# Front of a fused embedding, attention and feed-forward kernel: query matmuls, exponential of w's bias and order of loads

## The edit

Half of the queries (those of `hp` 0, four of eight matmul instructions of the trace) go between the key/value matmuls and the bias matmuls; the exponential of w's bias is made in two instructions, one for each token tile, and the second pair of averages waits for the second; SyncE waits for the landing of w's bias before it issues rows, xf, outw and the text loads, and the small load `shift` goes ahead of that wait.

```diff
             load(mask_sb[:, :, :], maskt, "loaded_mask")
-            load(pos_sb[:, :], pos, "loaded_text")
-            load(conv_sb[:, :, :], convw, "loaded_text")
+            load(shift_sb[:, :], shift_rows, "loaded_shift")
+            sp.wait_ge(s["loaded_wb"], 16)
             load(rows_sb[:, :, :], rows3, "loaded_rows")
             load(xf[:, :, :], x_flat, "loaded_xf")
             load(outw_sb[:, :, :], outw, "loaded_outw")
+            load(pos_sb[:, :], pos, "loaded_text")
+            load(conv_sb[:, :, :], convw, "loaded_text")
             load(spos_sb[:, :], spos, "loaded_text")
-            load(shift_sb[:, :], shift_rows, "loaded_shift")
...
             act.wait_ge(s["mix_consts"], 1)
-            a.activation(ew[:, :, :], wbm[:, :, :], ACT.Exp).then_inc(s["ew_ready"], 1)
+            for t in range(2):
+                r = slice(P * t, P * t + P)
+                a.activation(ew[:, :, r], wbm[:, :, r], ACT.Exp).then_inc(s["ew_ready"], 1)
...
+            def queries(hp):
+                for r in ROWS:
+                    last = mm(bank[4][r, L * hp:L * hp + L].rearrange("p (t l) -> p t l", t=2),
+                              wkvq_sb[r, 2 * F:3 * F], xs[r, :, hp, :], start=True, stop=True)
+                return last
+
+            queries(0)
             pe.wait_ge(s["bias_split"], 4)
...
-            for hp in range(2):
-                for r in ROWS:
-                    last = mm(bank[4][r, L * hp:L * hp + L].rearrange("p (t l) -> p t l", t=2),
-                              wkvq_sb[r, 2 * F:3 * F], xs[r, :, hp, :], start=True, stop=True)
-            last.then_inc(s["q_mm"], 1)
+            queries(1).then_inc(s["q_mm"], 1)
...
             numerators(0)
+            pe.wait_ge(s["ew_ready"], 3)
             denominators(1)
```

## The program it belongs to

```python
# F, L, H, D = 64, 256, 4, 64
q, k, v = proj(Wq, bq), proj(Wk, bk), proj(Wv, bv)     # (n, 256, 256) each
ew  = exp(w_bias * local_mask)                         # (256, 256), tokens t by s
ek  = exp(k)
num = einsum('ts,nsd->ntd', ew, ek * v)
den = einsum('ts,nsd->ntd', ew, ek)
y   = sigmoid(q) * num / den
h   = y @ out_w + out_b + flatten(x)
h   = layernorm(h) * ln_g + ln_b
h   = concat([h, text(x_txt)], axis=1)                 # 256 + 77 tokens
# text: emb[tokens]*8 + pos, causal conv, softmax-weighted positions
h   = h + attention(layernorm(h)); h = h + ffn(layernorm(h))
```

## Baseline

| what | value |
|---|---|
| time, three runs | 77.98, 76.18, 78.25 us (median 77.98) |
| profiled execution: time, span of its slowest core | 77.46 us, 75.7 us |
| spans of the 8 cores | 73.7 to 75.7 us |
| mean granted clock, slowest core; others | 0.974; 0.977 to 1.000 |
| busy: PE, DVE, ACT, POOL | 65.6, 50.9, 32.9, 32.4 us |
| landing of wkvq_sb, wb_sb, rows_sb, from issue | 5.0, 5.7, 6.1 us |
| issue of wkvq_sb, wb_sb, rows_sb (start) | 1.44, 1.83, 3.03 us |
| wqkv_sb: issue, from issue to landing | 10.89 us, 5.8 us |

### One profiled run, no edit

One profiled execution on the slowest core, in us unless ns is written; L12 is line 12 of the kernel. 1 busy time (PEld: TensorE's weight loads), 2 busy tenths in 40 slices (PEclk: granted clock), 3 DMA queues, 4 the chain that ended last, 5 costly groups with the idle time before them and its releaser, 6 DMA issues.

```text
span 75.7 us, 1670 instructions; the slowest of 8 cores (73.7 to 75.7 us)
## 1 busy us (share of the span) xinstructions
PE 65.6 (87%) x596; PEld 44.0 (58%) x596; DVE 50.9 (67%) x133; ACT 32.9 (43%) x78; POOL 32.4 (43%) x88
## 2 busy tenths in 40 slices
PE   5915999995968999999899999899999999999910
PEld 2305659982347947975455475453586476777900
DVE  3803539999773175884886989965685976955750
ACT  0702269712211145335975576469200176864300
POOL 5888032648612000330358676877400800754400
PEclk9998579999999999999999999999999999999998
DMA  0949922994399931001111100000000000000014
GB/s 0 192 97 318 275 65 45 307 322 164 39 159 172 196 72 34 23 23 34 36 34 38 33 23 9 0 0 0 9 0 0 0 0 0 0 9 0 0 38 142
DMA packets 3966, 5.51 MB, mean 73 GB/s; under 512 B 1117, under 2 KB 2806, under 8 KB 3958
## 3 DMA queue, kind: packets, MB, share of 16 engines
q1 hardware_dynamic: 3262, 3.78, 17.2%
q0 software_dynamic: 320, 1.20, 9.0%
q10 hardware_dynamic: 376, 0.43, 2.7%
HBM read 5.73 MB, written 0.34 MB: 80 GB/s over the span
## 4 chain that ended last, share of the span: by engine, by line
PE 66%; DVE 14%; ACT 6%; issue 6%; POOL 3%; DVEq 0%
PE banks L1140 8%; PE banks L822 7%; PE banks L905 6%; PE banks L1017 6%; PE banks L1159 5%; ACT probs L483 4%; PE banks L912 4%; DVE rden L555 4%; PE banks L1006 4%; PE banks L972 4%; PE banks L1035 3%; POOL rs_x L327 3%; PE banks L982 2%; PE banks L834 2%; PE banks L1027 2%
## 5 line engine op out<-in xcount | busy, mean ns | idle before, releaser
L689 DVE TENSOR_REDUCE mx<-banks 111x2 f32<-111x222 f32 (+2 forms) x24 | 13.8, 612 | 3.9 <-PE banks L982 3.8
L483 ACT ACTIVATE probs<-banks 128x666 f32<-128x666 f32 (+2 forms) x24 | 10.9, 509 | 3.7 <-PE banks L1006 3.6
L375 POOL TENSOR_SCALAR_AFFINE_SELECT probs<-probs 128x256 f32<-128x256 f32 (+1 forms) x24 | 8.9, 391 | 5.4 <-ACT probs L483 5.2
L822 PE MATMUL banks<-const-bfloat16-1.0 128*128 128x512 bf16 x26 | 8.0, 442 | 0.8 <-PEq L1233 0.8
L382 POOL TENSOR_TENSOR hTl<-hh,hTh 128x333 f16<-128x333 f32 x5 | 4.0, 803 | 6.6 <-ACT hTh L506 6.4
L359 POOL TENSOR_SCALAR mhl<-mx 111x6 f16<-111x6 f32 x8 | 2.1, 258 | 9.9 <-DVE mx L689 9.9
L905 PE MATMUL banks<-xlnT,wqkv_sb 128*128 128x128 f32 (+1 forms) x48 | 6.3, 281 | 0.0
L905 PEld LDWEIGHTS banks<-xlnT,wqkv_sb 128*128 128x128 f32 x48 | 5.7, 192 | 0.7 <-ACT xlnT L439 0.5
L1017 PE MATMUL banks<-probs,V 128*32 128x333 f32 (+2 forms) x96 | 5.8, 345 | 0.0
L1140 PE MATMUL banks<-xfl,wgu_sb 128*128 128x333 f16 x20 | 5.8, 306 | 0.0
L1140 PE MATMUL banks<-xfh,wgu_sb 128*128 128x333 f16 x20 | 5.8, 306 | 0.0
(11 more groups left out here) (142 smaller groups left out, 141.5 us busy)
## 6 DMA issues: line engine op xcount, KB each, us to landing
wqkv_sb<-in_wqkv_t SPq DMA_DIRECT2D x1, 768.0 KB, 5.8
wgu_sb<-in_wgu POOLq DMA_DIRECT2D x1, 768.0 KB, 8.5
sel_sb<-in_select SPq DMA_DIRECT2D x1, 512.0 KB, 6.6
rows_sb<-in_rows SPq DMA_DIRECT2D x1, 384.0 KB, 6.1
wd_sb<-in_wd POOLq DMA_DIRECT2D x1, 384.0 KB, 7.9
xs<-in_x_mix SPq DMA_DIRECT2D x2, 128.0 KB, 3.6
wb_sb<-in_wbt ACTq DMA_DIRECT2D x1, 256.0 KB, 5.7
xf<-in_x_flat SPq DMA_DIRECT2D x1, 256.0 KB, 6.5
```

Of the source, the lines that this page charges most:

```text
L375: g.affine_select(out=blk, in_=blk, compare_op=ALU.is_ge, fill=0.0, base=0, pattern=[[0, 2], [1, rows]], channel_multiplier=-1).then_inc(s ...
L483: a.activation(probs[0:rows, pr, :, QOFF[kt]:QOFF[kt] + QW[kt]], pair[0:rows, :].rearrange("p (e w) -> p e w", e=2)[:, :, off:off + QW[kt] ...
L689: last = v.tensor_reduce(mx[0:QT, pr, t, :], both[:, :, off:off + QT * (t + 1)], axis=AX.X, op=ALU.max)
L822: mm(dst, ones[:, 0:P], ones, start=True, stop=True)
```

## Timing with the edit

Run time went up by 2.9%.

| | before | after |
|---|---|---|
| time, median | 77.35 us (76.18 to 78.25) | 78.71 us (78.17 to 79.06) |
| ratio, 95% interval | | 1.029 [1.017, 1.041] |
| profiled execution: time, span of the slowest core | 77.46 us, 75.7 us | 78.17 us, 76.4 us |
| spans of the 8 cores | 73.7 to 75.7 us | 75.0 to 76.4 us |

By the medians the change costs 1.8%. That it is slower is clear, whether by over 2% is not. The forecast was 77.5 us, 0.5 us less than the median of the first three runs before, of which the sum explains 0.3 us; the median after lies just past the end of the range, 78.7 us, and on the wrong side of the kernel before.

What follows compares the result with a forecast made beforehand. The start was taken as bound by the landing of the packed weights, then the in-order chain TensorE, VectorE, GpSimd. Weights -0.4, gate +0.2 and clock -0.1 gave -0.3 us; with the spread of earlier runs, 77.5 us, range 76.0 to 78.7.

Steps and rivals of the forecast that it cites:

- the sum: Weights -0.4 us, gate +0.2 us, less time at the low clock -0.1 us, together -0.3 us.
- nearly no slack: Held loads in near 12 to 12.6 us; VectorE wants the text at 13.38 us less the gain.
- -0.4 us for the weights: At the start, the packed weights wkvq_sb should land some 0.4 us earlier, with pos, conv, rows and xf held.
- +0.2 for the gate: Before y: tanh starts about 0.3 us later and the gate too; its multiply may cost 0.2 us on y.
- -0.1 for the clock: Less time at the low clock, 0.50 in the slice from 7 us, would save 0.1 us.
- The held 1 MB: Loads issued from near 7 us, when w's bias lands; at about 300 GB/s in near 12 to 12.6 us.
- the rest is a tie: Keys' first exponential starts near 9.7 us, both end near 10.5, first half of ew near 10.85.
- The way to the other side: Text loads, last in line, land at 15 us; VectorE stands 1.7 us before resid: 79.7 us; over 2% slower 0.13.

## Review

### Why the prediction was wrong

The main cause of the loss (ratio 1.029 [1.017, 1.041], medians 77.35 and 78.71 us) is the wait of SyncE for the landing of w's bias, called the hold here. It makes two groups of loads late that stand in the middle of in-order instruction lists: the three text loads in front of VectorE's second pair of inverses, and xf with the bias rows in front of GpSimd's gate, the multiply that VectorE's product y needs. With the hold deleted and all else of the change kept, the kernel took 1.002 [0.997, 1.008] of the time before (by the medians of all runs 0.9% more, so a remainder may lie elsewhere). With the hold kept, the text loads issued ahead of it and the gate put ahead of the addition of xf, it took 1.001 [0.997, 1.006]. With the text loads alone moved ahead it took 1.009 [1.003, 1.015], and with the gate alone moved ahead, the text still late, 1.022 [1.011, 1.032]. So the late text is the larger of the two; late xf alone costs about 1%, and with both late the later one decides, so the two don't add up.

The step that failed is the overlap: the prediction took the held loads to be in before anything wanted them, called the slack of the text "nearly no slack", gave its lateness no term, and gave xf none either. Its sum had -0.4 us for the weights, +0.2 for the gate and -0.1 for the clock; the runs showed about nothing for the first and more time, not less, at the low clock, and the missing term decided: the text's first operation came 1.1 us later in the mean of the cores (12.24 to 13.36 us), the gate 0.8 us (11.47 to 12.31 us), the first transposes 1.05 us.

Point by point:

- **"The held 1 MB is in at 12 to 12.6 us, nearly no slack."** The text's last load landed at 13.52 us on the slowest core, 4.56 us from the start of its issue. Two things were left out. The queues move 34 GB/s from 7 to 8 us, the first full microsecond behind the end of the hold at 6.8 us, and 190 GB/s in the next, since hardly anything was left in flight (43 GB/s from 6 to 7 us); from 11 to 12 us they move 133 GB/s at a DMA share of 1.02. By 12 us some 960 KB were moved from 8 us on, and the text was still not in. And the 768 KB of wqkv_sb, issued at 10.89 us before, now follow at 9.36 us, right behind the text. How much of the lateness is due to each of these was not measured apart. The Trainium skill, DMA: Bandwidth & Descriptors, Issuing engines are not separate DMA queues, says that DMAs run on the same 16 engines and interleave, whoever starts them; that agrees with the earlier masking of w's bias with the hold (ScalarE issues that load, SyncE the held ones), but no run here shows the same for text and wqkv_sb.
- **The slack was read from the slowest core alone.** 13.38 us for the text is the slowest core before. The others want it at 11.27 to 13.19 us, so a landing near 13.4 us is late for all of them. A core that is early and then waits gains nothing, and by the next point but one it can become the slowest: the slowest core after had its averages at 8.26 us, the second earliest of the eight.
- **xf had no term in the sum.** It was counted among the bytes only. GpSimd adds it ahead of the gate, though nothing wants that sum until the output matmuls. In the kernel before, the addition started at 9.93 us in the mean, ahead of the first inverse at 10.36 us, and that wait cost nothing; after, the addition starts at 11.47 us in the mean and the gate at 12.31 us, while the first inverse starts at 10.04 us.
- **"-0.1 us for less time at the low clock."** Wrong in sign for the slowest core. The stretch at 0.50 from 7 us goes, but TensorE then stands idle for 1.81 us behind the averages, waiting for the text, and its granted clock falls to 0.50 (1.2 of 2.4 GHz) for the output matmuls. From the first output matmul to the first transposes this core takes 7.29 us, the seven others 6.4 to 6.6 us. With the loads of the change alone, four cores whose clock fell there take 7.4 to 7.7 us, the four others 6.5 to 6.6 us: about 1 us more, and the slowest core is among them. In both executions no core that kept its clock has its first transposes later than 21.62 us, where the latest before was 21.38 us and the latest of all are 22.20 and 22.81 us: most of what the slowest core lost there came by the clock, behind the wait for the text. The timed executions fit: the slowest core had a mean granted clock of 0.972 to 0.978 in all four of the change and 0.970 to 0.978 in all four with its loads alone, and 0.991 to 1.000 in all ten of the new order without the hold (the kernel before is mixed: 0.974 in its profiled execution, where the clock fell earlier, at 7 us). But the clock isn't all of it: with the gate alone moved ahead, a core that kept its clock had its first transposes at 22.54 us, behind a text load that came at 15.0 us. No run separates the clock from the wait. The Trainium skill, TensorE: Matmul & The Clock Gate, HAM oscillation, describes the same pattern, matmuls that start cold behind a wait for a DMA, with waits of 3 to 5 us; the trace agrees in kind, behind a shorter wait (busy 0.10 and 0.09, then clock 0.58 and 0.50).
- **"The weights land 0.4 us earlier."** This looked confirmed: the first step that the weights release on ScalarE started at 5.00 us after against 5.39 us before, in the mean of the cores. But the five kernels with the hold have 5.12 us in the mean and the three without it 5.17 us, while single cores lie between 4.2 and 6.5 us. The gain was read from one core's 375 KB from 5 us up to the landing, 215 KB of which were others' bytes; that others' bytes flow then doesn't show that the weights wait for them. What does come earlier is w's bias: the masking of it starts at 6.97 us with the hold and at 7.55 us without. That buys nothing: the averages start at 9.21 and 9.29 us.
- **"The queries in front cost 0.2 us, the rest is a tie."** Not contradicted: with only the query and exponential parts the ratio is 1.004 [1.000, 1.008], 0.3 us; whether that is more than nothing stays open.
- **The way to the other side**, text loads at 15 us and 79.7 us, named the right mechanism, the text in front of the rest of VectorE's list, and got too small a chance, 0.13 for slower by over 2%. The text came at 13.5 us on the slowest core, not at 15.

### What to carry to other kernels

Before a load is held back, list every instruction that waits for it and what stands behind that instruction in its engine's list, on every core and not only on the slowest: here the text is wanted from 11.3 us on one core to 13.4 us on another, and the core that set the time after the change was one that came early and waited. The bytes in flight run out during a hold, and what is issued behind the held loads joins them; both were seen here, neither was priced alone. If bytes must be held, put the small loads with early readers ahead of the hold, and move additions that nobody wants yet behind the work that others wait for: that took the loss away here, and won nothing. And a gain on one landing, worked out from one core's rates, is worth little where the cores' landings differ by 2 us anyway.

### What the runs showed of the hardware

The length of one wait alone doesn't tell whether TensorE keeps its clock. Behind a wait of 1.70 us on one core of the kernel before, of 1.85 us on one with the compute parts alone and of 2.25 us on one with the loads alone, the granted clock went to 0.50; behind one of 2.83 us, on a core of the change with the gate ahead of xf, it stayed at 1.00. The same edit can therefore cost one core 1 us more than its neighbour, and the kernel's time, that of the slowest core, takes that one. In five of the eight profiled executions, those of before and after among them, the core with the longest span had a mean granted clock of at most 0.978.

The queues were as busy at 133 GB/s (share 1.02, between the issue and the landing of the text loads, whose rows hold at most 768 bytes) as at 342 GB/s (share 1.10), so bytes divided by the best rate can give too early a landing. Which loads moved in that microsecond was not looked at.
